# A two-phase attention schedule on one core: the first half of the queries first, row maxima spread across two units, and a start in blocks

## Chip, cores and metric

The kernel runs on one core of one Trainium2 chip. The metric is the time of one execution in microseconds (us) of device time, lower is better.

## What is computed

A transformer block with adaptive layer norms: `x = x + ga * attention(h)`, then `x = x + gb * ffn(h)`, with `h` a modulated layer norm. Two batches of T = 1024 tokens with 128 channels. What matters here is the attention, with 16 heads whose queries and keys are lifted to 32 latent channels and rotated:

```python
q_lat = q_lat * cos + _rotate_half(q_lat) * sin
k_lat = k_lat * cos + _rotate_half(k_lat) * sin
q_for_k = q_lat @ wqk_w.T + wqk_b
att = jnp.einsum('bhql,bhkl->bhqk', q_for_k, k_lat) * L ** (-0.5)
att = jnp.where(causal[None, None], att, -jnp.inf)
att = jax.nn.softmax(att, axis=-1)
y_lat = jnp.einsum('bhqk,bhkl->bhql', att, v_lat)
```

Behind it stands an FFN that only the upper half of each batch's tokens, ranked by a router score, goes through.

## The kernel before

**Engines.** PE is the matrix engine, ACT the scalar, DVE the vector, POOL the GpSimd engine; SP issues most DMAs. Each runs its own instruction list in order and waits on semaphores. The lists are written out by the program from one plan.

**Units.** The work is cut into 8 units (`NU`), each four heads (`G`) of one batch. A unit has 12 steps (`CHUNKS`, `NC`): one step is a block of 128 keys against a half (512) of the queries, with as many columns as the causal mask leaves. In before, `HALVES = [1, 0]`: steps 0 to 7 take the second half of the queries (widths 512 five times, then 384, 256, 128), steps 8 to 11 the first half (512, 384, 256, 128).

**A step.** PE computes scores of two pairs of heads into PSUM banks 0 to 3 (`scores`, L1143). ACT takes the exponentials into `probs`, a ring of three (`exps`, L490). POOL masks the diagonal block (L671). Two steps later (`LAG = 2`) PE multiplies with the values into bank 6 (`values`, L1157). At the end of a half ACT copies the output (`o_copy`, L521), PE transposes it (`norm`, L1166) and DVE divides by the sum.

**Maxima.** The exponential needs the row maximum first. So all scores are computed once before (`max_scores`, L1118, with the mask added by L1122), DVE reduces each bank (`row_max`, L825, one per item of `MAXES`, 38 items a unit, 11 with the first half of the queries and 27 with the second), and takes the minima of a half (L835 to L840). PE turns them into a row (`turn`, L1131), ACT copies it (L507) and sends it by a DMA of 16 KB (L513) into rows 96 and 97 of the query operand `stack`, so that the score matmul subtracts it. The operand of the keys has ones there. In before, the maxima of unit t + 1 run in steps 1 to 11 of unit t (`FIRST_MAX = 1`), those of unit 0 in a pass t = -1 that holds no scores.

**Preparation.** Unit t + 2 is prepared in unit t: eight projections on PE (`project`, L1098; four per half, queries and keys, plain and rotated), copies on ACT (L466), the rotation on POOL (`rotate`, L628 and L630, three operations), the query map on PE (`map_q`, L1104), a split into a high part (ACT, L474 and L482) and a low part (DVE L817, POOL `k_low` L637). SP sends the parts to DRAM (`stage`, L356 and L358, 512 and 256 KB) and reads them back in operand layout into `stack` (`load_keys` L364, `load_first_queries` L369, 768 KB each); ACT issues the later query loads (`load_queries`, L498). There are two `stack` buffers; a unit's keys can be loaded only when the scores of two units before are done. `s8` (loaded by `load_s8`, L336) holds the projections' operand.

**Order of the work.** `plan` (L105) spreads the 38 items over the steps by the cost of ACT's work in each; `JOBS`, `ROPE_STEP`, `KH_STEP` and `KL_STEP` place the preparation. The small products rotate through PSUM banks 4, 5, 7. `LATE` and `TAIL` place the output map, the second norm, the router, its ranking (`compare` on DVE, `rank`) and the FFN (`f1`, `gelu`, `f2`) of four token blocks (`ORDER`), from unit 6 on and behind the last unit.

**Start.** Unit 0's projections (`FIRST`) wait until `s8` is loaded for all 1024 tokens; ACT copies them, DVE rotates. Then the pass t = -1 runs, with the output maps and three row broadcasts (`rows`, L1050) in it.

## Time and profile before

| | us |
|---|---|
| runs, median of 3 (lowest, highest) | 485.64 (482.95 to 488.17) |
| profiled execution, time | 481.89 |
| profiled execution, span | 480.0 |
| PE busy | 400.8 |
| DVE busy | 310.7 |
| ACT busy | 267.0 |
| POOL busy | 196.3 |

The span runs from the first to the last instruction; the execution's time is measured from outside. Idle time of an engine matters only where the chain of waits runs through it. Ends of matmuls are modelled, so a busy PE is not PE at its peak.

### The profile page before, as it was taken

Reading aid. Unit: us, or ns where it says so; the run is one execution under the profiler, and the core shown is the slowest. Engines: PE = TensorE matmul, PEld = TensorE weight load, DVE = VectorE, ACT = ScalarE, POOL = GpSimd, SP = SyncE. Lnnn points to the kernel's source line nnn. Section 1 sums busy time; section 2 is a strip of 40 time slices with the busy share of each in tenths; the row PEclk is TensorE's granted clock in tenths of the full one; section 3 lists DMA queues with packets and bytes.
Section 4 is the critical chain, followed back from the end, with each engine's and each line's share of the span. In section 5 each row is a group of like instructions: output and inputs, shape, how many; then the busy total and the mean of one; then the engine's idle time right before and its main releaser. Section 6 shows DMA issues by size and latency. Waiting matters only on the chain.

```text
span 480.0 us, 7033 instructions
## 1 busy us (share of the span) xinstructions
PE 400.8 (84%) x2354; PEld 232.4 (48%) x2354; DVE 310.7 (65%) x671; ACT 267.0 (56%) x398; POOL 196.3 (41%) x184
## 2 busy tenths in 40 slices
PE   0884097759999999999999999999799798897595
PEld 0641064435555555455555555555454454375355
DVE  6786178926775875785787587578467841713766
ACT  2354025337657666666865766666654657823370
POOL 8000063435456377566745637556302110116600
PEclk9995555958999999999999999999999979999588
DMA  8159993693476379178547637914830000000011
GB/s 277 71 167 382 258 263 92 224 269 100 132 243 156 132 199 262 68 195 256 146 131 241 158 131 199 262 69 128 256 81 1 1 3 1 1 1 0 1 44 46
DMA packets 25890, 67.80 MB, mean 141 GB/s; under 512 B 2272, under 2 KB 7040, under 8 KB 22624
## 3 DMA queue, kind: packets, MB, share of 16 engines
q1 hardware_dynamic: 23376, 56.25, 39.0%
q10 hardware_dynamic: 2480, 11.11, 8.9%
q8 instruction: 20, 0.33, 0.3%
q14 instruction: 14, 0.11, 0.1%
HBM read 34.84 MB, written 30.41 MB: 136 GB/s over the span
## 4 chain that ended last, share of the span: by engine, by line
PE 54%; DMA 15%; DVE 13%; ACT 6%; issue 5%; POOL 3%; SPq 2%; ACTq 1%; DVEq 0%
PE ps L1118 14%; DMA stack<-operands 12%; PE ps L1157 10%; PE ps L1143 9%; DVE pm L825 4%; PE ps L1104 4%; ACT probs L490 3%; PE ps L1216 3%; PE ps L1207 3%; PE ps L1098 2%; PE ps L1122 2%; POOL parts L637 2%; DMA xs<-in_x 1%; PE ps L1195 1%; DMA s<-stack 1%
## 5 line engine op out<-in xcount | busy, mean ns | idle before, releaser
L825 DVE TENSOR_REDUCE pm<-ps 128x1 f32<-128x512 f32 (+3 forms) x304 | 192.1, 659 | 92.1 <-PE ps L1122 69.9
L490 ACT ACTIVATE probs<-ps 128x1024 f32<-128x1024 f32 (+1 forms) x192 | 152.0, 811 | 80.6 <-PE ps L1143 80.0
L1118 PE MATMUL ps<-stack 96*128 96x512 f32 (+3 forms) x384 | 140.4, 414 | 30.6 <-DMA stack<-operands 21.3
L1143 PE MATMUL ps<-stack 128*128 128x512 f32 (+3 forms) x384 | 116.6, 389 | 2.4 <-ACT probs L490 2.0
L1118 PEld LDWEIGHTS ps<-stack 96*128 96x128 f32 x384 | 72.1, 203 | 94.9 <-issue 77.3
L628 POOL TENSOR_TENSOR rope<-rope,tables 128x512 f32<-128x512 f32 x56 | 71.0, 1277 | 99.7 <-ACT rope L466 99.7
L671 POOL TENSOR_SCALAR_AFFINE_SELECT probs<-probs 128x512 f32<-128x512 f32 x64 | 40.6, 635 | 150.4 <-ACT probs L490 150.4
L1157 PE MATMUL ps<-probs,vu 128*32 128x512 f32 (+3 forms) x768 | 82.4, 502 | 5.0 <-ACT oc L521 5.0
L1143 PEld LDWEIGHTS ps<-stack 128*128 128x128 f32 x384 | 68.1, 197 | 17.9 <-issue 8.5
L466 ACT ACTIVATE rope<-ps,consts 128x512 f32<-128x512 f32 x64 | 43.3, 686 | 32.7 <-PE ps L1098 32.4
L1122 PE MATMUL ps<-maskb,identb 128*128 128x128 bf16 (+2 forms) x176 | 47.6, 270 | 0.0
L630 POOL TENSOR_TENSOR rope<-rope 128x512 f32<-128x512 f32 x28 | 35.7, 1275 | 2.2
L1098 PE MATMUL ps<-s,wsplit 96*128 96x512 f32 x64 | 32.7, 524 | 0.7 <-DMA s<-stack 0.7
L1122 PEld LDWEIGHTS ps<-maskb,identb 128*128 128x128 bf16 x176 | 18.1, 103 | 25.3 <-issue 19.5
L1157 PEld LDWEIGHTS ps<-probs,vu 128*32 128x32 f32 x768 | 15.5, 108 | 22.9 <-issue 10.5
L1104 PE MATMUL ps<-rope,weights 128*128 128x512 f32 x32 | 21.0, 744 | 5.5 <-DVE rope L953 5.5
L817 DVE SCALAR_TENSOR_TENSOR parts<-ps,bqk,parts 128x512 fp32r<-128x512 f32 x16 | 12.0, 750 | 14.6 <-ACT parts L474 14.6
L637 POOL TENSOR_TENSOR parts<-rope,parts 128x512 fp32r<-128x512 f32 x14 | 17.9, 1275 | 3.3 <-ACT parts L482 3.3
L1098 PEld LDWEIGHTS ps<-s,wsplit 96*128 96x128 f32 x64 | 14.4, 226 | 7.7 <-issue 6.8
L474 ACT ACTIVATE parts<-ps,bqk 128x512 fp32r<-128x512 f32 x16 | 11.0, 687 | 12.4 <-PE ps L1104 11.9
L860 DVE RECIPROCAL recd<-ps 128x16 f32<-128x16 f32 x16 | 4.0, 251 | 21.1 <-PE ps L1166 21.1
L1207 PE MATMUL ps<-late,weights 128*128 128x512 f32 x32 | 16.1, 649 | 0.4 <-ACT parts L556 0.4
(134 smaller groups left out, 371.9 us busy)
## 6 DMA issues: line engine op xcount, KB each, us to landing
operands<-parts SPq DMA_DIRECT2D x32, 512.0 KB, 2.8
stack<-operands SPq DMA_DIRECT2D x20, 768.0 KB, 9.2
stack<-operands ACTq DMA_DIRECT2D x12, 768.0 KB, 7.6
operands<-parts SPq DMA_DIRECT2D x32, 256.0 KB, 3.3
s<-q_scratch SPq DMA_DIRECT2D x21, 256.0 KB, 4.4
q_scratch<-stack SPq DMA_DIRECT2D x2, 2048.0 KB, 9.5
xs<-in_x SPq DMA_DIRECT2D x4, 256.0 KB, 7.1
tables<-in_tables SPq DMA_DIRECT2D x1, 1024.0 KB, 10.2
```

The costliest lines, as they stand in the source:

```text
L466: nc.scalar.activation(rope[:, rot, rope_at(u, a, half)], ps[:, prep_bank(u, "proj", n), :], ACT.Identity, bias=bias).then_inc(proj_ev, 1)
L490: nc.scalar.activation(probs[:, c % RING, 2 * pair:2 * pair + 2, 0:w], E[pair][:, :, 0:w], ACT.Exp).then_inc(exp_done, 1)
L628: nc.gpsimd.tensor_tensor(r, r, table[:, n:n + 512], ALU.mult).then_inc(rope_step, 1)
L630: nc.gpsimd.tensor_tensor(rope[:, 0, n:n + 512], rope[:, 0, n:n + 512], rope[:, 1, n:n + 512], ALU.add).then_inc(rope_done, 1)
L671: nc.gpsimd.affine_select(out=p, in_=p, compare_op=ALU.is_ge, fill=0.0, base=0, pattern=[[0, G], [1, 128]], channel_multiplier=-1).then_in ...
L825: nc.vector.tensor_reduce(pm[v % 2][:, i // 4, i % 4, j:j + heads, part], ps[:, work(t, "max", m), 0:heads * w].rearrange("p (j n) -> p j ...
L1098: mm(bank_free("proj", n, u, bank=prep_bank(u, "proj", n)), wsplit[:, 2 * a + rot, :], s8[:, a, 512 * half:512 * half + 512], start=True, ...
L1104: mm(bank_free("wqk", ph, u, bank=prep_bank(u, "wqk", ph)), wqk, rope[:, 0, rope_at(u, 0, half)], start=True, stop=True).then_inc(wqk_mm, 1)
L1118: ins = mm(bank[:, j, :], st[0:SR, 0, i // 4, j0 + j, 128 * (i % 4):128 * (i % 4) + 128], st[0:SR, 1, part, j0 + j, 0:w], start=True, stop ...
L1122: ins = mm(bank[:, :, w - 128:w], identb[:], maskb[:].rearrange("p (o n) -> p o n", o=1).to_broadcast([128, heads, 128]), start=False, sto ...
L1143: ins = mm(E[pair][:, n, 0:w], st[:, 1, k // 4, j, 128 * (k % 4):128 * (k % 4) + 128], st[:, 0, q, j, off:512], start=True, stop=True)
L1157: ins = mm(O[32 * j:32 * j + 32, off:512], vu[t % 2][:, k, j, :], probs[:, c % RING, j, 0:w], start=(k == 0), stop=(c in LAST), skip_group ...
```

## The change

The first half of the queries comes first in every unit: steps 0 to 3 are 512, 384, 256, 128 columns of the first half, steps 4 to 11 the second half. The maxima of unit v run from step 4 of unit v - 1 to step 1 of unit v (`MAX_AT`), those of unit 1 from step 5 to step 13 counted from unit 0's start. The pass t = -1 is gone: ahead of unit 0 stand only the 11 items of its first half, a turn, and four projections of unit 1 (`PRE`); its 27 other items run in steps 0 to 2. Unit 1 is prepared partly ahead of unit 0 and partly in its steps 0 to 4, unit 2 three steps later than the others (`SHIFT`). Unit 0's operand is loaded in two halves, and DVE rotates its projections straight from PSUM. The keys of both halves are freed only at a unit's end. Scores read 98 rows of the operands instead of 128, so the fill and copy of the spare rows go. Near the end, the third token block is now the first half of the second batch, and its output, norm and router map move into the last unit; the tail has another order.

```diff
-HALVES = [1, 0]
+HALVES = [0, 1]
-         for ph, q in enumerate(HALVES) for part in range(q, -1, -1) for i in range(4 * q, 4 * q + 4)
+         for ph, q in enumerate(HALVES) for part in range(q + 1) for i in range(4 * q, 4 * q + 4)
-FIRST_MAX = 1
-ORDER = [0, 1, 3, 2]
+ORDER = [0, 1, 2, 3]
...
-        (NU - 1, 6): [("f2", 0)], (NU - 1, 8): [("f2", 1)], (NU - 1, 11): [("weights", 0)]}
-TAIL = [("yT", 2), ("norm", 1), ("x1", 2), ("rank", 0), ("yT", 3), ("z", 2), ("x1", 3), ("z", 3),
-        ("zT", 2), ("router", 2), ("zT", 3), ("fin", 0), ("fin", 1), ("router", 3), ("f1", 2), ("compare", 1),
-        ("gelu", 2), ("f1", 3), ("f2", 2), ("gelu", 3), ("weights", 1), ("f2", 3), ("rank", 1), ("fin", 2),
-        ("fin", 3)]
+        (NU - 1, 6): [("f2", 0)], (NU - 1, 7): [("f2", 1)], (NU - 1, 8): [("yT", 2)], (NU - 1, 9): [("x1", 2)],
+        (NU - 1, 10): [("z", 2), ("weights", 0)], (NU - 1, 11): [("zT", 2), ("router", 2)]}
+TAIL = [("norm", 1), ("rank", 0), ("yT", 3), ("x1", 3), ("f1", 2), ("z", 3), ("fin", 0), ("fin", 1), ("zT", 3),
+        ("router", 3), ("gelu", 2), ("f2", 2), ("compare", 1), ("f1", 3), ("gelu", 3), ("weights", 1), ("f2", 3),
+        ("rank", 1), ("fin", 2), ("fin", 3)]
...
+SHIFT = {2: 3}
+PREP = [(2, 0, "proj", 0), (2, 1, "proj", 1), (3, 0, "proj", 2), (3, 1, "proj", 3), (5, 0, "wqk", 0), (5, 1, "proj", 4),
+        (6, 0, "proj", 5), (6, 1, "wqk", 1), (7, 0, "proj", 6), (7, 1, "proj", 7)]
+PREP_1 = [(0, 0, "wqk", 0), (1, 0, "proj", 2), (1, 1, "proj", 3), (2, 0, "proj", 6), (2, 1, "proj", 7), (3, 1, "wqk", 1)]
...
+ROPE_AT = by_step([(2, (0, 1)), (3, (1, 1))], [(3, (0, 0)), (4, (0, 1)), (6, (1, 0)), (8, (1, 1))])
+KH_AT = by_step([(0, 0), (4, 1)], [(8, 0), (10, 1)])
+KL_AT = by_step([(0, 0), (4, 1)], [(9, 0), (10, 1)])
...
+    QUERIES_AT[NC * (_u - 2) + 9, 1] = (_u, 0)
+    QUERIES_AT[NC * (_u - 2) + 12, 1] = (_u, 1)
+
+MAX_AT = {0: (0, 2), 1: (5, 13), **{v: (NC * (v - 1) + 4, NC * v + 1) for v in range(2, NU)}}
...
+                    turns.setdefault(g + 1, []).append(("turn", NM_END.index(m + 1), v))
...
+FIRST = [("proj", 0, 0), ("proj", 1, 0), ("proj", 4, 0), ("proj", 5, 0), ("wqk", 0, 0), ("proj", 2, 0), ("proj", 3, 0),
+         ("proj", 6, 0), ("proj", 7, 0), ("wqk", 1, 0)]
+PRE = [("max", m, 0) for m in range(NM_END[0])] + [("turn", 0, 0)] + [("proj", n, 1) for n in EARLY_PROJ[:4]]
...
             def load_keys(u, half):
                 sp.wait_ge(k_staged[half], 32 * (u + 1))
                 if u >= 2:
-                    sp.wait_ge(score_mm, 2 * (NC * (u - 2) + LAST[HALVES.index(half)] + 1))
+                    sp.wait_ge(score_mm, 2 * NC * (u - 1))
...
+            load_first_s8(0)
+            store_q8(0)
+            load_first_s8(1)
+            for i in range(1, QD):
+                store_q8(i)
+            for half in HALVES:
+                stage(0, 0, half)
+                stage(0, 1, half)
+                if half == 0:
+                    sp.wait_ge(q8_out[0], 32)
+                    load_s8(1)
+                load_first_queries(half)
+                load_keys(0, half)
...
             for u in range(1, NU):
-                for half in HALVES:
-                    stage(u, 0, half)
+                stage(u, 0, 0)
+                if u == 1:
+                    stage(u, 1, 0)
+                    load_keys(u, 0)
+                stage(u, 0, 1)
                 if u + 1 < NU:
...
                     load_s8(u + 1)
...
+                if u > 1:
+                    stage(u, 1, 0)
+                stage(u, 1, 1)
+                if u > 1:
+                    load_keys(u, 0)
+                load_keys(u, 1)
...
                 for rot, table in ((0, cosT), (1, sinT)):
-                    dve.wait_ge(proj_ev, proj_count(0, PROJ.index((a, half, rot))))
-                    r = rope[:, rot, rope_at(0, a, half)]
-                    ins = nc.vector.tensor_tensor(r, r, table[:, n:n + 512], ALU.mult)
-                then(ins)
+                    i = PROJ.index((a, half, rot))
+                    dve.wait_ge(proj_mm, proj_count(0, i))
+                    ins = nc.vector.scalar_tensor_tensor(out=rope[:, rot, rope_at(0, a, half)],
+                                                         in0=ps[:, BANK["proj", i, 0], :],
+                                                         scalar=cols[:, QB + 2 * a + rot:QB + 2 * a + rot + 1],
+                                                         in1=table[:, n:n + 512], op0=ALU.add, op1=ALU.mult)
+                    ins.then_inc(proj_ev, 1)
...
-                    ins = mm(E[pair][:, n, 0:w], st[:, 1, k // 4, j, 128 * (k % 4):128 * (k % 4) + 128],
-                             st[:, 0, q, j, off:512], start=True, stop=True)
+                    ins = mm(E[pair][:, n, 0:w], st[0:SR + 2, 1, k // 4, j, 128 * (k % 4):128 * (k % 4) + 128],
+                             st[0:SR + 2, 0, q, j, off:512], start=True, stop=True)
```

On PE, the end of the pass ahead of unit 0 and the first scores, before (L1118 and L1122 are a maximum item, L1131 the turn, L1143 scores, L1098 a projection of unit 2):

```order
L1118 MATMUL ps<-stack 128x512
L1122 MATMUL ps<-maskb,identb 128x128
L1131 MATMUL ps<-consts,nms 32x128
L1143 MATMUL ps<-stack 128x512 x2
L1098 MATMUL ps<-s,wsplit 128x512
L1143 MATMUL ps<-stack 128x512 x2
L1098 MATMUL ps<-s,wsplit 128x512
L1118 MATMUL ps<-stack 128x128 x4
```

The same place now (L1139 and L1143 are a maximum item, L1073 the row broadcasts, L1152 the turn, L1119 a projection, of unit 1 here, L1125 a query map, L1164 scores):

```order
L1139 MATMUL ps<-stack 128x512
L1143 MATMUL ps<-maskb,identb 128x128
L1073 MATMUL ps<-extra,ones 128x512 x3
L1152 MATMUL ps<-consts,nms 32x128
L1119 MATMUL ps<-s,wsplit 128x512 x4
L1139 MATMUL ps<-stack 128x512 x3
L1164 MATMUL ps<-stack 128x512 x2
L1139 MATMUL ps<-stack 128x512 x2
L1125 MATMUL ps<-rope,weights 128x512
L1164 MATMUL ps<-stack 128x512 x2
L1139 MATMUL ps<-stack 128x512 x7
L1164 MATMUL ps<-stack 128x384 x2
```

The turn that stood behind 27 items of the second half and 11 of the first now stands behind 11 items and the broadcasts, and unit 0's other items lie between its own scores.

On ACT, a unit's last step and the first of the next, before (L490 exponentials, L498 the 768 KB load of queries, L507 the copy of the turned minima, L513 its 16 KB DMA, L482 the high key part):

```order
L490 ACTIVATE probs<-ps 128x2x128 x2
L498 DMA stack<-operands 96x2048
L507 COPY nmT<-ps 32x128
L513 DMA stack<-nmT 2x16x128
L482 CAST parts<-rope 128x512
L490 ACTIVATE probs<-ps 128x1024 x2
```

The same place now, from step 0 of a unit to step 4 (L502 exponentials, L513 the load of queries, L536 the copy of the output, L479 copies of projections, L521 the copy of the turned minima, L528 its DMA):

```order
L502 ACTIVATE probs<-ps 128x1024 x2
L513 DMA stack<-operands 96x2048
L502 ACTIVATE probs<-ps 128x2x384 x2
L502 ACTIVATE probs<-ps 128x2x256
L536 COPY oc<-ps 128x512
L479 ACTIVATE rope<-ps,consts 128x512
L502 ACTIVATE probs<-ps 128x2x256
L521 COPY nmT<-ps 32x128
L528 DMA stack<-nmT 2x16x128
L479 ACTIVATE rope<-ps,consts 128x512
L502 ACTIVATE probs<-ps 128x2x128
L479 ACTIVATE rope<-ps,consts 128x512
```

The row of the first half stood eight steps ahead of the scores that read it; the row that is sent in step 2 now is read by step 4, and it follows the load of queries on the same queue.

## Rows read from the trace of the kernel before

**Rows 1.** The page: PE's share of the span; PE's clock in 40 slices.

```profile
PE 400.8 (84%) x2354; PEld 232.4 (48%) x2354; DVE 310.7 (65%) x671; ACT 267.0 (56%) x398; POOL 196.3 (41%) x184
...
PEclk9995555958999999999999999999999979999588
```

**Rows 2.** Stretches: length; PE, PEld, DVE, ACT, POOL busy; PEclk, DMA share, GB/s.

```profile
60.00:98.40 38.40, 31.11 (x99) 19.13 (x98) 31.95 (x64) 13.76 (x29) 17.64 (x14) 0.68 0.71 201
98.40:143.80 45.40, 40.40 (x217) 23.63 (x217) 27.97 (x49) 27.94 (x39) 22.32 (x22) 0.86 0.62 179
...
183.80:223.80 40.00, 38.46 (x239) 21.26 (x238) 28.44 (x52) 27.17 (x40) 26.15 (x25) 1.00 0.62 179
...
344.00:392.20 48.20, 41.17 (x250) 23.58 (x250) 32.39 (x78) 26.76 (x36) 5.04 (x9) 0.93 0.17 41
392.20:437.90 45.70, 41.04 (x274) 22.97 (x270) 12.82 (x37) 29.42 (x42) 5.92 (x10) 1.00 0.01 2
437.90:480.00 42.10, 29.63 (x259) 20.64 (x256) 28.27 (x85) 14.09 (x21) 14.71 (x12) 0.79 0.09 26
```

**Rows 3.** The chain of waits, 20 to 112 us: start, length, what.

```profile
45.61 0.87 PE ps L1098 x2
...
49.09 10.44 DMA stack<-operands
...
59.73 1.08 PE ps L1118 x4
```

**Rows 4.** The page's groups: line, engine, operation, count | busy, mean ns | idle.

```profile
L825 DVE TENSOR_REDUCE pm<-ps 128x1 f32<-128x512 f32 (+3 forms) x304 | 192.1, 659 | 92.1 <-PE ps L1122 69.9
...
L1118 PEld LDWEIGHTS ps<-stack 96*128 96x128 f32 x384 | 72.1, 203 | 94.9 <-issue 77.3
L628 POOL TENSOR_TENSOR rope<-rope,tables 128x512 f32<-128x512 f32 x56 | 71.0, 1277 | 99.7 <-ACT rope L466 99.7
...
L1143 PEld LDWEIGHTS ps<-stack 128*128 128x128 f32 x384 | 68.1, 197 | 17.9 <-issue 8.5
```

**Rows 5.** PE's timeline to 112 us: start, length, operation [idle before].

```profile
82.56 1.65 PE L1050 MATMUL ps<-extra,ones 128*128 128x512 f32 x2
...
98.39 1.19 PE L1143 MATMUL ps<-stack 128*128 128x512 f32 x2 [0.39 <-ACT nmT L507]
```

**Rows 6.** ACT's timeline, 20 to 112 us: the copied row and its DMA.

```profile
90.84 1.25 ACTq L513 DMA_DIRECT2D stack<-nmT  x1
...
98.03 0.25 ACT L507 COPY nmT<-ps 32x128 f32<-32x128 f32 x1 [5.22 <-PE ps L1131]
```

**Rows 7.** DMA issues of 180 to 262 us: count, KB, median us to landing.

```profile
operands<-parts SPq DMA_DIRECT2D x8, 512.0 KB, 2.8
stack<-operands SPq DMA_DIRECT2D x5, 768.0 KB, 6.5
stack<-operands ACTq DMA_DIRECT2D x4, 768.0 KB, 7.6
```

**Rows 8.** Stretches of one us, columns as in rows 2.

```profile
66.00:67.00 1.00, 1.00 (x4) 0.40 (x3) 0.84 (x2) 0.28 (x1) 0.92 (x2) 0.50 0.90 172
84.00:85.00 1.00, 1.00 (x5) 0.57 (x3) 0.70 (x2) 0.64 (x2) 0.83 (x1) 1.00 1.03 389
...
98.00:99.00 1.00, 0.61 (x2) 0.55 (x3) 0.00 (x0) 0.27 (x2) 0.00 (x0) 0.50 0.96 319
```

**Rows 9.** PE's timeline of unit 6 and of the tail.

```profile
348.17 0.66 PE L1118 MATMUL ps<-stack 96*128 96x128 f32 x4 [2.44 <-DMA stack<-operands]
...
450.86 2.05 PE L1195 MATMUL ps<-late,weights 128*128 128x512 f32 x2 [1.78 <-issue]
...
454.68 2.05 PE L1195 MATMUL ps<-late,weights 128*128 128x512 f32 x2 [0.92 <-issue]
...
465.55 7.31 PE L1216 MATMUL ps<-w2g,parts 128*128 128x128 f32 x64
```

**Rows 10.** ACT's timeline of unit 6.

```profile
380.22 1.28 ACT L490 ACT_TABLE_LOAD   x1
```

More of the change, by code:

```diff
@@ L96 @@
[L96 to L125 removed]
+EARLY_PROJ = [0, 1, 4, 5, 2, 3, 6, 7]
@@ new lines, in by_step @@
+def by_step(first, later):
+    at = {}
+    for u in range(1, NU):
+        for c, what in first if u == 1 else later:
+            at.setdefault((0 if u == 1 else NC * (u - 2) + SHIFT.get(u, 0)) + c, []).append((u, what))
+    return at
+ROPE_AT = by_step([(2, (0, 1)), (3, (1, 1))], [(3, (0, 0)), (4, (0, 1)), (6, (1, 0)), (8, (1, 1))])
+KH_AT = by_step([(0, 0), (4, 1)], [(8, 0), (10, 1)])
+KL_AT = by_step([(0, 0), (4, 1)], [(9, 0), (10, 1)])
+QUERIES_AT = {(1, 1): (1, 0), (5, 1): (1, 1)}
+for _u in range(2, NU):
+    QUERIES_AT[NC * (_u - 2) + 9, 1] = (_u, 0)
+    QUERIES_AT[NC * (_u - 2) + 12, 1] = (_u, 1)
@@ new lines, in _ @@
+            output_map()
+            pe.wait_ge(memsets, 9)
+            for kind, n, u in PRE:
+                if kind == "max":
+                    max_scores(u, n)
+                elif kind == "turn":
+                    for r in range(3):
+                        rows(r)
+                    turn(u, n)
+                else:
+                    project(u, n)
+            pe.wait_ge(bc_done, 3)
+            pe.wait_ge(wo_done, 1)
+            for t in range(NU):
+                if t < 2:
+                    pe.wait_ge(key_ones, t + 1)
+                for c in range(NC):
+                    if c in (0, LAST[0] + 1):
```

445 lines of the change are left out of this document (208 added, 237 removed).

## Prediction

> **What bounds the kernel now.** I read the page first, then a table of stretches cut at the first score matmul of each unit, then the chain of waits, then the timelines of PE and ACT where PE waits. The page says that PE is busy for 84% of the span and that its clock is low near the start and in places near the end [rows 1]. The table shows why the share misleads. A unit in the middle takes 40.0 us with PE busy for 38.5 of them at full clock; units 1 to 5 all take 40.0 or 40.2 us [rows 2]. So the middle is PE's own work plus 1.5 us, and only less work could shorten it. The time that can go lies at the edges: PE is busy for 31.1 of the 38.4 us ahead of unit 0, at a mean clock of 0.68; unit 0 takes 45.4 us; unit 6 takes 48.2; the tail behind the last unit is 42.1 us with 29.6 busy [rows 2]. The chain of waits says what holds the start: the eighth projection, the load of the keys (10.44 us) and then the first maximum at 59.73 [rows 3]. The first score follows only at 98.39 [rows 5], because all 38 maximum items of unit 0 stand ahead of it.
>
> **The change part by part.** All times below are of the profiled execution: span 480.0, time 481.89, so 1.89 us lie around the span. The median of the runs shown is 485.64, or 3.75 more.
>
> *Start (before 98.4 us to the first score).* Unit 0 is now read in blocks. The projections of its first half wait for half of the loads, all eight are done on PE before the second rotation, and the load of unit 1's blocks, which waited for the eighth projection at 46.5 [rows 3], no longer holds back the keys. Those now wait for their own staging, which ends near the same time as before plus one landing of 2.8 us [rows 7], so I put their issue at 46.5 instead of 49.1. Landing is bounded by 6.5 us [rows 7] and 10.44 us [rows 3]; I take 8.5, nearer to the middle since the second half's staging still shares the engines. The first maximum then starts at 55. Eleven items follow instead of 38. They run at half clock as the before's did at 66 us [rows 8]; eleven row maxima at 0.66 us [rows 4], 1.5 us for the first bank and 0.6 for the minima end at 64. PE meanwhile goes on to the three row broadcasts, of which one took 1.65 us at half clock [rows 5]: 62.4 plus 5.0 is 67.4. The turn comes behind them, then the copy of 0.25 us and the issue of up to 1.25 us [rows 6] and the landing. How long this row of 16 KB takes to land is not shown: the only reader near is 7.5 us behind its issue [rows 5, 6], so it lies between 0 and 7.5; the nearest transfer is a staging transfer with 2.8 us [rows 7], and I take that. The first score is then at 70.5, 28 us earlier.
>
> *Unit 0 (before 45.4 us).* What was left out comes back here: 27 items of unit 0, four projections and two query maps of unit 1. The 27 items stand in steps 0 to 2, and there DVE is the slower engine: 27 times 0.66 us [rows 4] and one split of a query half is 18.5 us. PE's work there is less. An item is mostly one matmul of 512 columns with one weight load, like a projection, of which two took 0.87 us at half clock [rows 3], so 0.22 at full; four heads in one item took 1.08 at half clock, 0.54 at full; with the mask I take 0.27. Then 27 items are 7.3 us, four projections and two maps (of 1.02, half of the router map's 2.05 [rows 9], same shape) 2.9, and 28% of the scores with two value steps some 5: 15 us. Behind it stand minima, turn, copy, issue and landing with nothing else for PE but a value step and a query map: 22.7 us until step 4. Steps 4 to 11 hold 30 items of unit 1 and all preparation of unit 2. PE's whole work in this unit is 38.5 plus 19 items (5.1), four projections and two maps (2.9), less two value steps and a norm of a unit in front, which there is not (1.5): 45. Less 15 that is 30 us, at PE's pace; I write 30.3 with a wait or two. Unit 0 takes 53 us and ends at 123.5 instead of 143.8: a lead of 20.3.
>
> *Unit 1.* The preparation of unit 2 is shifted by three steps, so its second key half is split on POOL only in steps 0 and 1 of unit 1, behind a rotation of three operations of 1.28 us [rows 4]. SP stages both key halves before it loads either. The load of the first keys goes out about 9 us into unit 1 and lands 6.5 us later [rows 7], at 15.5; the first maximum that reads them is the first operation of step 4. Steps 0 to 3 hold 1280 of the 4608 score columns, so PE is there after 28% of 38.5, or 10.7 us. PE idles about 5 us; bounds are 0 (PE late anyway) and 9 (the load takes the 10.44 us of the start).
>
> *Units 2 to 5.* The keys are freed only at a unit's end as before for half of them, but maxima start at step 4 instead of step 1, so the load has 10.7 us for its 6.5. The idle on keys goes. What is late next is the row of the second half. Its last maximum is in step 1, its turn in step 2, and the score of step 4 reads it: turn, copy, issue and 2.8 us are about 4 us, and PE has two value steps, four projections and a norm in between, about 3.5 us; ACT must pass four projection copies, two score steps and a copy of the output there, so it can be late too. I take 0.6 us more per unit: 40.6 instead of 40.0, or 2.2 us in all over the 160.2 of before. Bounds: 1.5 us less per unit (no idle at all) and 4 us more (rival below).
>
> *Unit 6.* Before, PE waited 2.44 us for keys [rows 9], with no projections left as cover, and a part ran at half clock (mean 0.93 [rows 2]). The first of these goes, about half of the second; the table loads around the square roots (1.28 us each [rows 10]) stay. 43 instead of 48.2.
>
> *Unit 7.* Eight items of its own maxima are left over, 2.2 us. The third block's output, norm and router map now lie in steps 8 to 11 instead of in the tail: PE 3.5 us, and the router map is blocked until ACT has loaded the square root's table and DVE has normalised; 1 us of it shows. 45.7 becomes 52.5; with all of it hidden 48, with both table loads exposed 56.
>
> *Tail.* One block fewer goes through the chain to the last router map: two such maps lie 3.8 us apart [rows 9] and the block's own output step a little less, 5.7 together. Against it the comparison of the second batch now stands on PE behind the second FFN product of block 2 (half of 7.31 us [rows 9]), which waits for its gelus: 3.6 back. 42.1 becomes 40.
>
> The edits that cost nothing: scores read 98 rows instead of 128, and weight loads of 96 and of 128 rows take 203 and 197 ns [rows 4], so rows don't count. The fill and copy of 32 spare rows go, off the chain; two small fills on POOL stay under the first loads. The rotations of unit 0 read the projections on DVE without ACT's copy, which trades one hop for longer work on DVE; taken as even, 2 us to either side.
>
> *Sum:* 480.0 − 28 + 7.6 + 5 + 2.2 − 5.2 + 6.8 − 2.1 = 466.3; with 1.89 around it 468.2, against 481.89: 13.7 us or 2.8% less. The runs shown lie higher than the profiled one, and a new set may lie between; I forecast 470.
>
> **The rivals.** *Nothing is late at step 4 and unit 1 doesn't stall.* For it: DVE and ACT have room, 28.4 and 27.2 us in 40 [rows 2], and the key load has slack. Then 5 and 2.2 us go and the units lose their 1.5 of idle half: 458 on the scale of the sum (468.2).
>
> *The row of the second half is queued behind the queries.* This is the case that ends slower. In units 1 to 6 ACT issues the 768 KB load of the next unit's second query half at the end of step 0, and the 16 KB row follows on the same queue some 6 us later, while two key loads run on SP. Alone such a load lands 7.6 us after its issue [rows 7], which would be at 10.1 us of the unit, just ahead of step 4. Two key loads of 768 KB issued together take 6.5 us, some 240 GB/s; by this estimate three such loads, begun 1.5 us into the unit, end near 12, and the row behind them near 15: PE waits 4 us per unit. Over six units that is 24 us less the 3.6 already counted: 488.6 on the scale of the sum, 1.4% slower. It decides from 3.1 us more per unit on, where the gain of 13.7 and 1% are used up. Against it: no wait on this row shows in before, where the row also follows the queries on that queue; but there it has most of a unit's half to land, so nothing is proved. The Trainium skill speaks for it (DMA: Bandwidth & Descriptors, section Queues, rings and completion order): each engine takes the descriptors of one issuing engine's ring in ring order and turns between rings packet by packet. By that rule the row cannot overtake the queries, and the wait would be here what this rival says; no row of this case shows it either way.
>
> *The clock stays low in unit 0.* After the wait for the first row PE may be at half clock, as it was at 98 us after a pause [rows 8], and a stretch of maxima did not lift it (0.50 at 66, full only at 84 when the broadcasts ran [rows 8]). Then the 15 us of steps 0 to 2 take some 27 and PE, not DVE, sets them: 8 us more, 476 on the same scale.
>
> *The period grows.* With no maxima in steps 2 and 3, ACT's four copies, exponentials, output copy and row copy there set the pace; 2 us more per unit over six units and the gain is mostly gone: 480 on that scale.
>
> **How the numbers follow.** The forecast gets 0.47, no stalls 0.18, the low clock 0.12, the longer period 0.11, the queued row 0.12. A measurement tells about 1%, 4.9 us, from no change. Faster by over 1% are the first three, 0.77; within 1% the longer period, 0.11; slower the queued row, 0.12. The range reaches below to 454, past the case of no stalls and the lower bound at unit 7, and above to 492, which takes in the queued row; what is left out is about 1 in 10 on either side together with the steps' own errors.
>
> **What would show it.** Right: the first score near 70; unit 0 of about 53 us, DVE nearly full until its step 3; one wait of PE on a stack load of about 5 us in unit 1 and none later; 40 to 41 us between the first scores of units 2 to 5; no idle on keys at unit 6's start; a tail near 40. Wrong: PE waiting on the row load at step 4 in every unit, PE below full clock in unit 0, a period over 42 us, or a first score behind 80.

## The result and the profile after

The changed kernel takes 539.92 us, median of 4 runs (537.93 to 543.14), against 485.67 for the kernel before: 1.1175 times as long, 95% interval 1.1129 to 1.1221. The forecast was 470, with a range of 454 to 492. The profiled execution has a span of 538.8 us. From here on executions of one kernel can lie 20 us apart, with TensorE's clock at half for longer in the longer ones; so each edit is read by its waits and stretches, by its time only where that is clear, and a ratio to the kernel before is that of the faster executions.

The page of the changed kernel (PE's share; PE's clock in 40 slices), against [rows 1]:

```profile
PE 434.3 (81%) x2354; PEld 251.5 (47%) x2354; DVE 302.0 (56%) x671; ACT 264.7 (49%) x392; POOL 192.0 (36%) x184
...
PEclk9995565659988997999899799979976999798777
```

PE has the same 2354 matmuls and is busy for 33.5 us more. The clock now falls again and again through the whole span (in the stretches below PEclk is its mean: 1.00 is full clock, 0.50 half). The stretches of the changed kernel, cut at the first score of each unit and at the end of the last score (columns as in [rows 2]):

```profile
60.00:72.08 12.08, 9.81 (x24) 4.50 (x24) 5.76 (x13) 4.76 (x9) 2.05 (x2) 0.77 0.39 92
72.08:143.30 71.22, 64.34 (x254) 36.04 (x252) 39.75 (x70) 32.40 (x47) 32.13 (x31) 0.69 0.46 138
143.30:192.55 49.25, 42.14 (x238) 23.17 (x238) 28.97 (x52) 27.57 (x41) 27.12 (x26) 0.93 0.55 157
192.55:240.75 48.20, 41.24 (x238) 23.22 (x238) 27.52 (x51) 27.05 (x40) 25.95 (x25) 0.93 0.51 149
...
384.08:436.65 52.57, 44.67 (x246) 25.69 (x246) 32.00 (x75) 26.83 (x36) 6.35 (x10) 0.84 0.27 75
436.65:488.70 52.05, 46.04 (x280) 26.89 (x282) 20.73 (x58) 30.30 (x41) 4.47 (x8) 0.93 0.01 1
488.70:538.77 50.07, 32.40 (x268) 22.21 (x268) 25.57 (x76) 16.33 (x25) 15.75 (x13) 0.77 0.07 22
```

The first score is at 72.08 and unit 7 takes 52.05 us, both within 2 us of the forecast. Everything between is longer: unit 0 takes 71.2 us, unit 1 49.3, units 2 to 5 47.6 to 48.2 each, unit 6 52.6, the tail 50.1. PE's timeline shows where PE stood still (start, length, operation [idle before, what ended it]):

```profile
110.75 0.80 PE L1119 MATMUL ps<-s,wsplit 96*128 96x512 f32 x1 [5.15 <-DMA s<-q_scratch]
...
160.24 0.63 PE L1139 MATMUL ps<-stack 96*128 96x128 f32 x4 [3.99 <-issue]
...
202.38 0.60 PE L1187 MATMUL ps<-consts,oc 128*128 128x128 f32 x4
207.88 1.11 PE L1139 MATMUL ps<-stack 96*128 96x128 f32 x4 [4.91 <-DMA stack<-nmT]
...
514.54 6.19 PE L1237 MATMUL ps<-w2g,parts 128*128 128x128 f32 x32 [4.45 <-issue]
520.66 0.65 PE L1221 MATMUL ps<-consts,late 1*128 1x1 f32 x8
```

The wait at 160.24, in unit 1, has no releaser in the profile; the first keys of unit 2 were issued at 152.4 and landed 7.7 us later, at 160.1. The line at 207.88 returns in units 2 to 6: in step 4 PE waits 4.3 to 4.9 us for the 16 KB row of minima, `stack<-nmT` (2.64 in unit 6). What this wait costs is more than itself. Unit 2 cut into the part ahead of it, the wait, the part after it, and the rest:

```profile
192.60:202.90 10.30, 9.81 (x71) 5.51 (x70) 5.22 (x11) 7.52 (x13) 6.64 (x7) 1.00 1.03 307
202.90:207.90 5.00, 0.10 (x2) 0.02 (x1) 0.55 (x2) 0.73 (x2) 4.71 (x5) 0.76 0.62 146
207.90:214.00 6.10, 6.10 (x29) 4.58 (x30) 2.55 (x4) 2.05 (x2) 3.36 (x3) 0.64 0.00 0
214.00:240.70 26.70, 25.14 (x139) 13.02 (x137) 19.20 (x35) 16.75 (x24) 11.14 (x11) 1.00 0.40 121
```

The granted clock falls to half in the wait and is 0.64 in the 6.1 us behind it, so that 6.1 × 0.64 = 3.9 us of work at full clock take 6.1. The 4.9 us of wait cost 7.1 us.

### The profile page after: what moved, and what is told of

Read it like the earlier page. It is cut to its first block and busy times, and to the rows that moved or that the text cites. A ratio compares the mean times of both kernels' runs of the same rounds, so it can differ in the third digit from the quotient of the medians.

```text
span 538.8 us, 7097 instructions
## 1 busy us (share of the span) xinstructions
PE 434.3 (81%) x2354; PEld 251.5 (47%) x2354; DVE 302.0 (56%) x671; ACT 264.7 (49%) x392; POOL 192.0 (36%) x184
## 5 line engine op out<-in xcount | busy, mean ns | idle before, releaser
L842 DVE TENSOR_REDUCE pm<-ps 128x1 f32<-128x512 f32 (+3 forms) x304 | 189.8, 658 | 118.9 <-PE ps L1143 94.6
L502 ACT ACTIVATE probs<-ps 128x1024 f32<-128x1024 f32 (+1 forms) x192 | 150.8, 810 | 126.4 <-PE ps L1164 126.3
L1139 PE MATMUL ps<-stack 96*128 96x512 f32 (+3 forms) x384 | 145.4, 441 | 42.7 <-DMA stack<-nmT 21.2
L1139 PEld LDWEIGHTS ps<-stack 96*128 96x128 f32 x384 | 80.6, 226 | 110.4 <-issue 81.1
L1164 PE MATMUL ps<-stack 98*128 98x512 f32 (+3 forms) x384 | 125.2, 419 | 1.8 <-ACT probs L502 1.8
L1178 PE MATMUL ps<-probs,vu 128*32 128x512 f32 (+3 forms) x768 | 88.6, 537 | 2.0 <-ACT oc L536 2.0
L1164 PEld LDWEIGHTS ps<-stack 98*128 98x128 f32 x384 | 73.9, 216 | 17.9 <-issue 7.0
L479 ACT ACTIVATE rope<-ps,consts 128x512 f32<-128x512 f32 x56 | 38.4, 691 | 39.3 <-PE ps L1119 39.3
L1143 PE MATMUL ps<-maskb,identb 128*128 128x128 bf16 (+2 forms) x176 | 52.1, 296 | 0.0
L1119 PE MATMUL ps<-s,wsplit 96*128 96x512 f32 x64 | 30.9, 500 | 8.7 <-DMA s<-q_scratch 5.1
L1143 PEld LDWEIGHTS ps<-maskb,identb 128*128 128x128 bf16 x176 | 19.7, 112 | 27.8 <-issue 22.1
L1125 PE MATMUL ps<-rope,weights 128*128 128x512 f32 x32 | 20.0, 710 | 6.5 <-DVE rope L978 6.2
L1119 PEld LDWEIGHTS ps<-s,wsplit 96*128 96x128 f32 x64 | 13.3, 210 | 23.5 <-issue 17.4
L487 ACT ACTIVATE parts<-ps,bqk 128x512 fp32r<-128x512 f32 x16 | 11.0, 687 | 26.1 <-PE ps L1125 26.1
L1237 PE MATMUL ps<-w2g,parts 128*128 128x128 f32 x128 | 18.8, 317 | 6.0 <-issue 5.3
L1237 PEld LDWEIGHTS ps<-w2g,parts 128*128 128x128 f32 x128 | 18.1, 230 | 9.4 <-issue 8.5
```

The source lines that it names most:

```text
L479: nc.scalar.activation(rope[:, rot, rope_at(u, a, half)], ps[:, BANK["proj", n, u], :], ACT.Identity, bias=bias).then_inc(proj_ev, 1)
L502: nc.scalar.activation(probs[:, c % RING, 2 * pair:2 * pair + 2, 0:w], E[pair][:, :, 0:w], ACT.Exp).then_inc(exp_done, 1)
L842: nc.vector.tensor_reduce(pm[v % 2][:, i // 4, i % 4, j:j + heads, part], ps[:, BANK["max", m, v], 0:heads * w].rearrange("p (j n) -> p j ...
L1119: mm(bank_free("proj", n, u), wsplit[:, 2 * a + rot, :], s8[:, a, 512 * half:512 * half + 512], start=True, stop=True).then_inc(proj_mm, 1)
L1139: ins = mm(bank[:, j, :], st[0:SR, 0, i // 4, j0 + j, 128 * (i % 4):128 * (i % 4) + 128], st[0:SR, 1, part, j0 + j, 0:w], start=True, stop ...
L1143: ins = mm(bank[:, :, w - 128:w], identb[:], maskb[:].rearrange("p (o n) -> p o n", o=1).to_broadcast([128, heads, 128]), start=False, sto ...
```

## Where the row was

The forecast let the row land 2.8 us after its issue. ACT issues it at 200.44 and PE goes on at 207.88. Three rows say what else was on the way (source lines of the loads in 192 to 209 us: first and last issue, then issue to landing): SP's two loads of keys, then ACT's load of queries, then the row.

```profile
L377 SPq DMA_DIRECT2D stack<-operands x2: 319/325/331, 195.0 to 200.4; - x2
DMA to landing us min/median/max: 7.7/8.9/10.1
...
L513 ACTq DMA_DIRECT2D stack<-operands x1: 310/310/310, 194.1 to 194.1; - x1
DMA to landing us min/median/max: 6.9/6.9/6.9
...
L528 ACTq DMA_DIRECT2D stack<-nmT x1: 621/621/621, 200.4 to 200.4; - x1
```

The queries of ACT's own queue landed at 194.1 + 6.9 = 201.0, and the row still needed until 207.8. The first keys landed at 195.0 + 10.1 = 205.1, the second at 200.4 + 7.7 = 208.1. The packets by queue (q1 is SP's, q10 ACT's; packets, MB, share) of 201.2 to 206.0 and of 206.0 to 206.8:

```profile
DMA packets 158, 1.10 MB, mean 229 GB/s; under 512 B 25, under 2 KB 25, under 8 KB 25
...
q1 hardware_dynamic: 157, 1.08, 94.7%
...
q10 hardware_dynamic: 34, 0.02, 7.5%
q1 hardware_dynamic: 8, 0.02, 7.2%
```

In the first stretch the row, issued by then, moves nothing, and SP's keys move 1.08 MB; it moves when they are through. The trace of the kernel before held a delay as long, hidden by slack. There the row was issued at 184.34, 1.2 us behind the load of queries on its own queue; the same view of 188.2 to 191.9 and of 191.9 to 192.7 has on ACT's queue 73 packets of 7 KB on average (queries), then 41 of 0.5 KB (the row):

```profile
q10 hardware_dynamic: 73, 0.52, 58.3%
...
q10 hardware_dynamic: 41, 0.02, 11.1%
```

So the row took over 7.6 us in the kernel before too, and no line of waits showed it, since its reader came later still. But there it stood behind the queries of its own queue. Those queries and SP's second keys, both issued at 183.1, shared the time: the same view of 185.2 to 191.2 has packets of both queues.

```profile
q1 hardware_dynamic: 115, 0.79, 55.8%
q10 hardware_dynamic: 84, 0.69, 46.7%
```

Why the row in the changed kernel had no such share beside SP's keys is not shown.

## The experiments

All times of a row are of its profiled execution, in us, with units cut as above; "steps 0-3" is the part of unit 0 ahead of its step 4, "2-5" the mean of four units. The prediction cut unit 7 from the tail 1.6 us later; its 52.5 and 40 stand here by the cut used above.

| kernel | first score | steps 0-3 | unit 0 | unit 1 | 2-5 | unit 6 | unit 7 | tail | span |
|---|---|---|---|---|---|---|---|---|---|
| before | 98.4 | | 45.4 | 40.0 | 40.1 | 48.2 | 44.1 | 43.7 | 480.0 |
| forecast | 70.5 | 22.7 | 53 | 45 | 40.6 | 43 | 50.9 | 41.6 | 466.3 |
| changed | 72.1 | 27.9 | 71.2 | 49.3 | 47.9 | 52.6 | 52.1 | 50.1 | 538.8 |
| a1 | 74.8 | 27.9 | 71.5 | 49.3 | 45.2 | 49.2 | 59.4 | 50.0 | 535.1 |
| a2 | 72.4 | 27.8 | 71.2 | 49.1 | 43.8 | 48.1 | 52.1 | 50.4 | 518.6 |
| a3 | 74.1 | 29.0 | 68.1 | 52.4 | 47.9 | 52.7 | 52.0 | 50.2 | 541.0 |
| a4 | 73.9 | 23.0 | 64.0 | 48.5 | 47.9 | 49.9 | 50.1 | 42.0 | 519.7 |
| b1 | 71.8 | 27.8 | 71.1 | 45.5 | 41.2 | 46.8 | 51.2 | 49.9 | 501.2 |
| b2 | 71.9 | 27.5 | 71.0 | 48.7 | 48.1 | 52.7 | 51.9 | 50.1 | 538.6 |
| b3 | 72.4 | 28.8 | 65.0 | 50.8 | 41.2 | 43.4 | 49.7 | 42.0 | 488.2 |
| c3 | 70.3 | 29.5 | 64.7 | 44.9 | 41.2 | 44.8 | 52.1 | 43.7 | 485.3 |
| c1 | 77.3 | 28.2 | 64.0 | 43.2 | 41.4 | 44.5 | 51.3 | 43.6 | 489.3 |
| c2 | 73.2 | 28.0 | 67.8 | 43.4 | 41.2 | 47.2 | 52.7 | 45.3 | 494.4 |
| d1 | 76.6 | 24.8 | 59.4 | 47.9 | 41.2 | 44.8 | 51.9 | 45.2 | 490.5 |
| d2 | 74.8 | 26.1 | 64.5 | 49.0 | 41.3 | 44.9 | 52.0 | 45.2 | 495.5 |

**a1: the queries behind the row.**

```diff
-    QUERIES_AT[NC * (_u - 2) + 12, 1] = (_u, 1)
+    QUERIES_AT[NC * (_u - 2) + 15, 1] = (_u, 1)
```

> One edit to the changed kernel: ACT issues the 768 KB load of the second query half in step 3, behind the 16 KB row, instead of in step 0, ahead of it. In the changed kernel PE waits 4.9 us at step 4 of every middle unit, the row's packets run only 5.8 us after its issue, and the unit takes 47.8 to 48.2 us instead of 40.0. Own-queue theory (the row stands behind the queries on ACT's queue): the row lands about 2.4 us after its issue, the wait goes, the middle units take 40 to 41 us and the time falls by some 35 us to about 505. Shared-engines theory (the row stands behind the two key loads on SP's queue, 1536 KB at about 230 GB/s): the keys start and end some 2 to 3 us earlier since the queries no longer share with the staging before them, a wait of 2 to 3 us stays, the clock still falls behind it, and the time falls by 10 to 20 us to 520 to 530.

Two executions, 536.9 and 516.7 us. The wait became 1.2 to 2.0 us and did not go: by the own-queue theory it should have gone, by the theory of shared engines 2 to 3 us should have stayed. The queries cost the row time through the keys: without them the second keys, which follow the staging, are issued 4.8 us into unit 2 and not 7.9, and the row behind them is there sooner. The stretches of units 2 and 4 of this run, and PE's timeline at step 4 of units 2 to 5:

```profile
195.63:238.11 42.48, 39.20 (x238) 21.64 (x238) 27.52 (x51) 26.94 (x40) 26.02 (x25) 1.00 0.57 168
...
281.03:328.95 47.92, 43.86 (x238) 24.34 (x238) 27.49 (x51) 27.05 (x40) 22.45 (x23) 0.89 0.52 149
```

```profile
207.29 0.66 PE L1139 MATMUL ps<-stack 96*128 96x128 f32 x4 [1.23 <-DMA stack<-nmT]
...
250.23 0.66 PE L1139 MATMUL ps<-stack 96*128 96x128 f32 x4 [1.69 <-DMA stack<-nmT]
...
293.46 1.01 PE L1139 MATMUL ps<-stack 96*128 96x128 f32 x4 [2.00 <-DMA stack<-nmT]
...
341.08 0.86 PE L1139 MATMUL ps<-stack 96*128 96x128 f32 x4 [1.70 <-DMA stack<-nmT]
```

All four waits are short. Behind the first two the clock stayed up (units of 42.5 and 42.9 us), behind the last two it fell (47.9 and 47.5 us), and the second and the fourth are equally long.

**a2: the second key half behind the row.**

```diff
+                if u >= 1 and half == 1:
+                    sp.wait_ge(row_in[1], 16 * u)
```

> One edit to the changed kernel: SP issues the load of the second key half (768 KB) only when the row of the unit in front has landed; the queries stay ahead of the row. Shared-engines theory: only one key load stands before the row, which then lands about 203 to 204 on the scale of unit 2 instead of 207.8; the wait at step 4 falls from 4.9 to at most 1 us, the clock stays up, the middle units take 40 to 41.5 us, the time falls by 30 to 40 us to about 500 to 510. Own-queue theory: nothing changes for the row, the wait stays at 4 to 5 us, the time within 5 us of 540. Keys-themselves theory (PE would have waited for the first key half anyway, which lands at 205.1): the wait falls to about 2 us only, the time to 520 to 525.

520.5 us (1.069 of before), the time of the third theory. With the queries still ahead of it the row landed 3.6 us after its issue (200.63; SP, which waits for it, issues the second keys at 204.26), and units 2 and 3 took 42.6 and 42.5 us: the own-queue theory is out, the keys on the other queue held the row. What was left in units 2 and 3, 1.36 and 1.28 us, was for the first keys themselves. In units 4 and 5 PE still waited 1.59 and 1.43 us for the row, the clock fell behind that, and they took 44.3 and 45.8 us:

```profile
204.54 0.63 PE L1141 MATMUL ps<-stack 96*128 96x128 f32 x4 [1.36 <-DMA stack<-operands]
```

**b1: each transfer by the time it is due.**

```diff
-    QUERIES_AT[NC * (_u - 2) + 12, 1] = (_u, 1)
+    QUERIES_AT[NC * (_u - 2) + 15, 1] = (_u, 1)
...
+                if u >= 1 and half == 1:
+                    sp.wait_ge(queries_in[1], 16 * (u + 1))
...
                     stage(u, 1, 0)
+                    load_keys(u, 0)
                 stage(u, 1, 1)
-                if u > 1:
-                    load_keys(u, 0)
                 load_keys(u, 1)
```

> Three edits to the changed kernel, all to when transfers go out: the first key half is loaded as soon as its own staging has landed and not behind the staging of the second; the second query half is loaded in step 3, behind the row; the second key half waits for these queries. Nothing is computed otherwise. Shared-engines theory: between the start of a unit and the row of step 2 only 768 KB of keys and 768 KB of staging are left, the keys land near 8 us into the unit and the row 2.4 to 3 us after its issue; the wait at step 4 is at most 0.5 us, the clock stays at full in units 2 to 5, which take 40.0 to 40.8 us each, unit 1 some 42, unit 6 some 48, and the time falls by about 40 us to 495 to 503. Rival (moved, not removed: the queries or the second keys are late at step 6 or step 9 instead): the wait at step 4 goes, one of 1 to 3 us stands at the first item of the second query half, the clock falls there, and the units stay at 42.5 to 48.

503.3 us (1.041, 1.032 to 1.051): 36.6 us less than the changed kernel. Unit 3 of this run, and PE's waits over units 2 to 5 (line, releaser: us, times, longest):

```profile
229.51:270.71 41.20, 39.12 (x238) 21.65 (x238) 27.57 (x51) 26.94 (x40) 26.04 (x25) 1.00 0.59 174
```

```profile
PE ps L1140 <- DVE parts L835: 2.8, 4, 0.7
PE ps L1140 <- DVE pm L843: 2.0, 8, 0.3
PE ps L1153 <- DVE nms L858: 1.5, 4, 0.5
PE ps L1179 <- ACT oc L537: 0.5, 2, 0.2
PE ps L1140 <- DMA stack<-nmT: 0.3, 1, 0.3
```

The wait for the row is down to 0.3 us in four units and the clock stays at 1.00. Nothing came late at step 6 or 9, so the rival falls. The units take 41.2 us, a little over the 40.0 to 40.8 expected: PE stands still for 2.1 us of one, and some 1.6 of these are waits for DVE.

**a3: the projection's input ahead of the staging in unit 1.**

```diff
                     load_keys(u, 0)
+                    load_s8(2)
                 stage(u, 0, 1)
-                if u + 1 < NU:
+                if 1 < u and u + 1 < NU:
```

> One edit to the changed kernel: SP issues the load of unit 2's projection input ahead of the staging of unit 1's second query half, not behind it. Wait theory: the wait of 5.15 us at 105.6 in unit 0 goes, and with it the stretch of 13.6 us at half clock that begins 4 us after it; unit 0 falls from 71.2 to 59 to 62 us and the time by 9 to 12 us. Rival (the clock of unit 0 is low whatever is waited for): the wait goes, the stretch at half clock stays or grows, and the time falls by 0 to 5 us.

542.6 us. The wait of 5.15 us is gone, unit 0 is 3.1 us shorter and unit 1 3.2 us longer, with a lower mean clock in both (0.67 and 0.81, from 0.69 and 0.93): the rival held, though the time rose by 2.7 us where it had a fall of 0 to 5. The part of unit 0 from step 4 on is at 0.76 with PE busy for 37.7 of 39.1 us:

```profile
103.10:142.20 39.10, 37.73 (x170) 21.00 (x170) 22.48 (x38) 21.71 (x31) 15.94 (x16) 0.76 0.49 149
```

**a4: the comparison first in the tail.**

```diff
-        ("router", 3), ("gelu", 2), ("f2", 2), ("compare", 1), ("f1", 3), ("gelu", 3), ("weights", 1), ("f2", 3),
+        ("router", 3), ("compare", 1), ("gelu", 2), ("f1", 3), ("f2", 2), ("gelu", 3), ("weights", 1), ("f2", 3),
```

> One edit to the changed kernel: in the order of the tail the comparison of the second batch stands directly behind the last router map, ahead of the gelus and the second FFN product of block 2, and the first FFN product of block 3 ahead of the second of block 2, as in the kernel before. Order theory: DVE's chain of compares (10.9 us) starts at about 511 to 512 instead of 521.4, the tail falls from 50.0 to 41 to 44 us and the time by 6 to 9 us. Rival (PE's own products at half clock set the end): the compares start early but the last FFN product ends where it does now, 529.6, and the time falls by 0 to 3 us.

Executions of 521.5 (profiled) and 536.4 us. The tail went from 50.1 to 42.0, as the theory of the order said; the edit moves the first FFN product of block 3 ahead as well. PE's timeline of this run; the comparison now follows the last router map by 1.87 us, where it followed by 11.67:

```profile
496.62 1.10 PE L1216 MATMUL ps<-late,weights 128*128 128x512 f32 x2 [0.92 <-issue]
498.49 0.62 PE L1221 MATMUL ps<-consts,late 1*128 1x1 f32 x8 [0.77 <-ACT late L558]
```

The rest of its gain is chance, and tells more than the edit: up to the tail this program is the changed kernel, and yet steps 0 to 3 of unit 0 took 23.0 us and not 27.9. The same stretch in the changed kernel and then in a4:

```profile
72.08:99.98 27.90, 27.52 (x83) 15.89 (x81) 17.27 (x31) 10.29 (x16) 14.97 (x15) 0.51 0.38 114
```

```profile
73.92:96.92 23.00, 19.30 (x83) 10.57 (x81) 17.89 (x31) 10.75 (x17) 14.09 (x15) 0.93 0.45 139
```

As many matmuls in both (x83), DVE busy for 17.3 and 17.9 us: at a clock of 0.93 PE has room beside DVE, at 0.51 PE is the bound.

**b2: the row broadcasts ahead of the first maximum.**

```diff
+            for r in range(3):
+                rows(r)
             pe.wait_ge(memsets, 9)
...
-                    for r in range(3):
-                        rows(r)
                     turn(u, n)
...
-PRE = [("max", m, 0) for m in range(NM_END[0])] + [("turn", 0, 0)] + [("proj", n, 1) for n in EARLY_PROJ[:4]]
+PRE = [("max", m, 0) for m in range(NM_END[0])] + [("proj", 0, 1), ("turn", 0, 0)] + [("proj", n, 1) for n in EARLY_PROJ[1:4]]
```

> One edit to the changed kernel: the three row broadcasts stand ahead of the first maximum, where PE waits 5.8 us for keys, instead of between the last of the eleven maxima and the turn; one projection stands ahead of the turn. Pause theory (in the changed kernel the clock falls to half at 72.4, behind the pauses of 0.3 and 1.6 us at 68 to 70, and stays there for 30.7 us): the pauses get shorter, the clock is full from about 60 on and does not fall before the wait at 105, steps 0 to 3 of unit 0 take 22 to 23 us instead of 27.9, unit 0 is 63 to 65 instead of 71.2 and the time falls by 6 to 9 us. Rival (a stretch of maxima at the start does not hold the clock, whatever stands ahead of it): the clock falls within 10 us of the first score, unit 0 stays at 68 to 72, the time within 4 us of 540.

540.5 us, steps 0 to 3 27.5 us: the rival held, though PE's pauses ahead of the first score did not get shorter either (2.21 us ahead of the turn and 2.15 after the projections), so the pause theory was not really tried by this run.

**b3: the edits of b1, a3, a4 and b2 together.**

> The edits of the transfer order, of the rows ahead of the maxima, of the projection load ahead of the staging in unit 1 and of the comparison first in the tail, all together. By the theory that each of these waits is a cause of its own: units 2 to 5 at 40 to 40.8 us, unit 0 at 53 to 58, unit 1 at 41 to 43, unit 6 at 46 to 48, unit 7 at 50 to 52, the tail at 42, the first score near 70: 470 to 482, so between 3 us and 15 us less than the kernel before at 485. Rival (the clock is low in unit 0 and 1 for 30 to 60 us with or without pauses, and units 6 and 7 keep their excess): 485 to 495, no better than the kernel before.

491.7 us (1.016, 1.008 to 1.024): units 2 to 5 (41.2), unit 7 and the tail came within 0.5 us of what was expected and unit 6 (43.4) below it; unit 0 (65.0) and unit 1 (50.8) did not, and the rival's 485 to 495 held.

**c3: b1, a3 and a4, and unit 2's first keys one step earlier.**

```diff
+KH_AT[11].remove((2, 0))
+KL_AT[12].remove((2, 0))
+KH_AT.setdefault(10, []).append((2, 0))
+KL_AT.setdefault(11, []).append((2, 0))
```

> The changed kernel with the edits of the transfer order, of the projection load ahead of the staging and of the comparison first, and one more: unit 2's first key half is split in steps 10 and 11 of unit 0 instead of 11 and 12, so that it can be staged and loaded when unit 1 starts (in the run with four edits PE waited 3.2 us for these keys in step 4 of unit 1, and the clock fell to half for 13.7 us there). Theory (this key load is the whole excess of unit 1): the wait goes, unit 1 takes 42 to 44 us instead of 50.8, the time is 481 to 487. Rival (the excess comes with the clock, which falls there anyway): 47 to 51 us for unit 1, 488 to 492.

490.6 us (1.012, 1.004 to 1.020). Unit 1 fell from 50.8 (b3) to 44.9 us, a little over what the theory gave, and the wait for keys became one of 1.53 us for the row; the profiled total fell by 2.9 only, since unit 6, unit 7 and the tail, which the edit does not touch, took 5.6 us more than in b3 at a lower clock (0.96, 0.93 and 0.82 against 1.00, 1.00 and 0.85).

**c1 and c2: the pauses ahead of unit 0 filled.** c1 is c3 with the edit below (DVE makes the minima behind the eleventh maximum, then the rest); c2 has the broadcasts of b2 too.

```diff
-PRE = [("max", m, 0) for m in range(NM_END[0])] + [("turn", 0, 0)] + [("proj", n, 1) for n in EARLY_PROJ[:4]]
+PRE = [("max", m, 0) for m in range(NM_END[0])] + [("max", NM_END[0], 0), ("turn", 0, 0)] + [
+    x for n in range(4) for x in [("max", NM_END[0] + n, 0)][n == 0:] + [("proj", EARLY_PROJ[n], 1)]]
...
-        items = list(range(NM_END[0] if v == 0 else 0, NM))
+        items = list(range(NM_END[0] + 4 if v == 0 else 0, NM))
```

> The kernel with the edit of unit 2's keys, and four maxima of the second query half moved ahead, between the row broadcasts and the first score: one ahead of the turn, three between the four projections, where PE pauses for 0.3 and 1.6 us in the changed kernel. Pause theory: with these pauses filled the clock stays up behind the broadcasts, steps 0 to 3 of unit 0 hold 23 maxima instead of 27 and take 19 to 21 us instead of 27.9, unit 0 takes 50 to 56 us, the time is 466 to 476, 2 to 4 per cent less than the kernel before. Rival (a stretch of maxima falls to half clock whatever stands ahead): the clock falls within 10 us of the first score as in three of four runs so far, unit 0 takes 60 to 66 us, the time is 478 to 488.

> As the filled start, with the three row broadcasts ahead of the first maximum, where PE waits for keys. Theory of the earlier row: PE does four maxima and a projection while DVE makes the minima and the row lands, the first score is 1 to 2 us earlier than with the broadcasts in their place, the time 1 to 2 us less (465 to 475 if the clock stays up). Rival: without the broadcasts behind the first maxima nothing lifts the clock ahead of unit 0, the first 20 us of it run at half, and the time is 5 to 10 us more than with the broadcasts in their place.

c1: 490.8 us, median of ten from 483.5 to 497.4, ratio 1.0058 (1.0008 to 1.0109); c2: 495.5, with one execution of four at 478.0. In both the clock fell behind the first score as the rivals said, and steps 0 to 3 took 28 us with four maxima fewer. In c1 the start became longer, too (77.3).

**d1 and d2: products that nobody reads.** d1 is c1, d2 is c3, each with one more product behind every maximum of steps 0 and 1 of unit 0.

```diff
                             max_scores(u, n)
+                            if t == 0 and c < LAG:
+                                mm(ps[:, 6, 0:256], ones[:], diag.rearrange("p r b c -> p (r b c)")[:, 0:256],
+                                   start=True, stop=True)
```

> The filled start, and behind every maximum of steps 0 and 1 of unit 0 one product more on PE, of 256 columns in float32 (like a row broadcast), into a bank that nothing uses there; it adds work and computes nothing that is read. Question: is the half clock at the head of unit 0, which most runs show, a matter of the kind of work (the clock rose behind the broadcasts at 65.6 in the changed kernel and at 83.5 in the kernel before)? Work theory: the clock rises within 7 us of the first score and stays, the 14 products are hidden beside DVE at full clock, unit 0 takes 52 to 57 us and the time is 470 to 478, 1 to 3 per cent less than the kernel before. Rival (chance of where the fall comes): the clock is at half for 15 us or more as in the runs without them, each product then costs 0.6 us, unit 0 takes 66 to 72 us and the time is 490 to 500.

> The kernel with unit 2's keys (maxima not moved ahead, 27 of them in steps 0 to 2), with the same products of 256 columns behind the 18 maxima of steps 0 and 1. Work theory: the clock rises within 7 us of the first score, steps 0 to 3 take 23 to 25 us, unit 0 takes 54 to 58 instead of 64.7, the time is 475 to 482. Rival: half clock stays for 15 us or more, 18 products cost 10 us, unit 0 takes 70 to 75 and the time is 495 to 502.

494.6 us (1.023) and 496.6, both times of the rival. Steps 0 to 3 in c1, in d1 and in d2:

```profile
77.26:105.40 28.14, 22.95 (x79) 13.74 (x77) 16.42 (x29) 11.38 (x18) 15.82 (x15) 0.68 0.51 150
```

```profile
76.58:101.40 24.82, 22.09 (x107) 14.57 (x105) 16.24 (x27) 10.88 (x17) 15.85 (x15) 0.93 0.56 160
```

```profile
74.82:100.90 26.08, 22.14 (x113) 15.70 (x111) 18.91 (x31) 10.52 (x17) 15.68 (x16) 1.00 0.54 154
```

The clock stood at 0.93 in d1 and 1.00 in d2, and with 28 matmuls more (x107; each of the 14 products is two) the stretch of d1 is 3.3 us shorter: of the clock the work theory gave the right sign. It is not proved by two profiles: of eleven without the products ten have 0.51 to 0.68 in these steps, but a4 has 0.93. Of the time the theory was wrong: in d1 unit 1 took 47.9 us instead of 43.2, in part at half clock behind a later pause, and the tail 1.6 more; in d2 unit 0 took 64.5 as in c3. No version was clearly faster than the kernel before; what decides where the clock falls in units 0 and 1 was not settled.

## Why the prediction was wrong

The parts of the forecast and what they became add up to the 72.5 us between 466.3 and 538.8: the first score 1.6, unit 0 18.2, unit 1 4.3, units 2 to 5 29.2, unit 6 9.6, unit 7 1.1, the tail 8.5.

- *Start: right.* The first maximum was put at 55 and stands at 55.38, the first score at 70.5 against 72.1.
- *Units 2 to 5: the step that failed.* The row of the second half, which the score of step 4 reads, was the right wait, priced at 0.6 us with a landing of 2.8 taken from a staging transfer that ran under other load. Measured: 7.4 us to landing, 4.9 us of wait, 2.2 us of half clock behind it. With the transfers in order of need (b1) the units take 41.2, near the 40.6 of the forecast.
- *The rival that ended slower* named this row, this place and this sign: it had the row near 15 us into the unit and a wait of 4 us, and in unit 2 the row came at 15.3 and the wait was 4.9. What it left out is the half clock behind the wait. What it had wrong is what held the row: the keys on SP's queue, not the queries on its own (a2), which only put the keys off (a1). In the kernel before the row did stand behind the queries, though the prediction says that no row shows it. By the rule that was cited for the rival (the Trainium skill, DMA: Bandwidth & Descriptors, section Queues, rings and completion order), engines turn between rings packet by packet. The trace of the kernel before agrees for the two loads of 183.1; in the changed kernel the row got no such turn, with none of its packets in 4.8 us while 157 of SP's passed, and why stays open. The 7.6 us that the rival took for a load alone is the median of 5.3 and 5.4 without a load of keys beside it and 9.9 and 10.7 with one, and of the 3.6 us that it took as counted only 2.2 are in the sum.
- *Unit 0: two steps.* Steps 0 to 3 were put at 22.7 us and take 23.0 where the clock stays up (a4); they took 27.9 at 0.51, which is the rival of the low clock: priced at 8 us and worth 4.9, given a chance of 0.12 and there in most runs. Then I took the preparation of unit 2 as covered. SP loads its input behind a staging that waits for the query map of step 3: 5.15 us of wait and 13.7 us at half clock behind it. Removing the wait alone gained 3.1 us here and lost 3.2 in unit 1 (a3). What decides the clock in this unit stays open.
- *Unit 1: the wait for unit 2's keys* was put at about 5 us and was 3.99; the half clock around it (0.93 over the unit) was not in the sum. With the keys earlier unit 1 takes 44.9 (c3) and 43.2 (c1).
- *Unit 6 and unit 7.* Unit 7 was near (50.9 against 52.1, and 49.7 at full clock in b3). Unit 6 has the same wait for the row and 17 us at half clock; with the transfers in order of need it takes 43.4 at full clock (b3) and 44.5 to 47.2 in the others, against the 43 of the forecast.
- *Tail: mis-sized.* The comparison behind the FFN product was priced at 3.6 us. The order is worth 8.1 in a4 (50.1 to 42.0) and some 5 where the clock is lower (45.2 in d1 and d2): the product waits 4.45 us for gelus that need their table first, then runs 6.19, mostly at half clock. With the comparison first the tail is 42.0 to 45.3 against the 41.6 of the forecast.
- *What the change is worth with its waits out* (c3): 28.1 us at the start, given back by unit 0 (19.3 more than before), unit 1 (4.9), units 2 to 5 (4.7) and the end from unit 6 on (4.6): 485.3 against 480.0. The 27 maxima left out ahead of unit 0 come back inside it, and the lead is spent there. Of the 19.3 the forecast had 7.6; 6.5 are steps 0 to 3 at a clock of 0.56 (29.5 us against 23.0 in a4).

## What to carry to other kernels

When a transfer is moved close ahead of its reader, read its landing under the load of its new place: from the packets of each queue, stretch by stretch, and not from another transfer's median, nor from a list of waits, which is silent as long as there is slack. Then issue transfers in the order in which they are due, across queues, and hold back a large one that is not due yet. And price a wait of TensorE with what the clock takes behind it: 4.9 us of wait were 7.1 us here.
